# A cross-attention and FFN kernel with a state-space scan: new fixed orders for every engine, and half batch 6's ternary FFN divided around the last routed FFN

**Trace summary.** One profiled execution on the slowest core, in us unless ns is written; L12 is line 12 of the kernel. 1 busy time (PEld: TensorE's weight loads), 2 busy tenths in 40 slices (PEclk: granted clock), 3 DMA queues, 4 the chain that ended last, 5 costly groups with the idle time before them and its releaser, 6 DMA issues. The chain is left out here.

```text
span 1457.1 us, 17591 instructions
## 1 busy us (share of the span) xinstructions
PE 1040.1 (71%) x5789; PEld 674.5 (46%) x5789; DVE 1172.2 (80%) x1975; ACT 808.4 (55%) x1714; POOL 763.8 (52%) x451
## 2 busy tenths in 40 slices
...
DMA packets 20415, 44.31 MB, mean 30 GB/s; under 512 B 2090, under 2 KB 3626, under 8 KB 20324
## 3 DMA queue, kind: packets, MB, share of 16 engines
...
## 5 line engine op out<-in xcount | busy, mean ns | idle before, releaser
L1280 POOL TENSOR_TENSOR acc<-acc,dBu 128x1024 f32<-128x1024 f32 x128 | 315.0, 2461 | 211.7 <-DVE dBu L952 210.2
L1273 POOL TENSOR_TENSOR dBu<-du,bcs 128x1024 f32<-128x1024 f32 x128 | 308.0, 2411 | 182.6 <-DVE du L1009 99.1
L789 ACT ACTIVATE DA<-delta,negA 128x256 f32<-128x256 f32 x512 | 223.2, 468 | 123.8 <-DVE dBu L952 115.4
L1286 POOL TENSOR_TENSOR arena<-arena 128x256 f16<-128x256 f32 (+1 forms) x176 | 129.3, 735 | 253.9 <-ACT arena L867 253.7
L952 DVE TENSOR_TENSOR dBu<-DA,bcs 128x512 f32<-128x512 f32 x256 | 177.2, 692 | 28.5 <-DVE DA L947 2.3
L947 DVE TENSOR_TENSOR_SCAN DA<-DA,carry,dBu 128x256 f32<-128x256 f32 x256 | 178.2, 742 | 7.4 <-POOL dBu L1273 4.1
L947 DVE TENSOR_TENSOR_SCAN DA<-DA,dBu 128x256 f32<-128x256 f32 x256 | 162.8, 681 | 6.2 <-ACT DA L789 4.7
L1114 DVE SCALAR_TENSOR_TENSOR arena<-arena,GU 128x256 f32<-128x256 f32 (+1 forms) x176 | 72.8, 414 | 79.9 <-ACT arena L861 79.4
L867 ACT ACTIVATE arena<-arena 128x256 f16<-128x256 f32 (+1 forms) x176 | 71.9, 408 | 84.4 <-DVE arena L1118 83.9
L639 PE MATMUL GU<-tT,wg_sb 128*128 128x256 f16 x352 | 98.8, 281 | 18.7 <-DVE arena L1118 11.5
L644 PE MATMUL GU<-arena,w1q 128*128 128x256 f16 (+1 forms) x352 | 89.1, 289 | 17.6 <-DVE arena L1118 13.6
...
## 6 DMA issues: line engine op xcount, KB each, us to landing
...
```

The lines of the kernel that those rows point to most:

```text
L789: last = nc.scalar.activation(dA[j][:, i, :], delta[s % 2][:, e, :], ACT.Exp, scale=negA[:, e * DS + n:e * DS + n + 1])
L1273: nc.gpsimd.tensor_tensor(dBu[k % 3][:, :, :], du[:, :, :], b_row, ALU.mult).then_inc(dbu_ready, 1)
L1280: nc.gpsimd.tensor_tensor(acc[:, :, :], acc[:, :, :], dBu[k % 3][:, :, :], ALU.add)\
L1286: nc.gpsimd.tensor_tensor(pl[c % 3][0:m, :], pb[c % 3][0:m, :], ph[c % 3][0:m, :], ALU.subtract)\
```

**Old kernel.**

| what | value |
|---|---|
| time, median of 3 runs | 1458.06 us |
| profiled execution: time, span | 1459.05 us, 1457.1 us |
| busy: VectorE, TensorE, ScalarE, GpSimd | 1172.2, 1040.1, 808.4, 763.8 us |
| mean granted TensorE clock | 0.824 of full |
| VectorE busy in 200-300, 300-400, ... 1000-1100 us | 94.35, 93.50, 92.65, 85.54, 92.35, 87.56, 76.74, 90.13, 86.09 us |
| VectorE busy in 1100-1150, 1150-1200, 1200-1250 us | 40.30, 38.15, 45.19 us |
| end of the last state's work on VectorE (half batch 7) | about 1275.9 us |
| one pass of attention, 16 matmuls of L601: at 1285.04, at 1400.23 us | 9.43, 9.86 us |

**Reference program.**

```python
# x (4,512,512), ctx (4,512,256); everything below is four residual steps
x = x + ssm(ctx, z=layernorm(x))     # in_proj, conv of 4 taps, silu, x_proj -> dt,B,C;
                                     # delta = softplus(dt_proj); 16 states a channel:
                                     # state = state*exp(delta*A) + (delta*u)*B ;  y += C*state
                                     # y = (y + D*u) * silu(z)
x = x + routed_ffn(layernorm(x))     # h = x + rmsnorm(x) @ wv @ wo;  h + silu(h2@w_gate)*(h2@w_up) @ w_down
                                     # only for rows with sigmoid(x.w_router) > 0.5, else x      (FF = 1408)
x = x + cross(layernorm(x), ctx)     # softmax(q k^T) of ctx, 512x512 per batch, times layernorm(x)
x = x + ternary_ffn(layernorm(x))    # silu(x@w1q) * (x@w3q) @ w2q, weights in -s, 0, +s        (HID = 1365)
```

**Change tried.** Only the text of `ORDER` changes; each engine's list holds the same words as before (864 on TensorE, 1039 on ScalarE, 797 on VectorE, 440 on GpSimd, 84 on SyncE). Shown are the boundary between half batches 4 and 5, and the end.

```diff
@@ ORDER["PE"] @@
...
-        bc13/4 Fg6/3 Fd4/3 Fu6/3 Fd5/3 Fg7/3 bc14/4 Fu7/3 bdt/5 Fg8/3 Fd6/3 Fu8/3 Fd7/3 Fg9/3 bc15/4 Fu9/3 Fd8/3 Fg10/3
-        bc0/5 Fu10/3 bc1/5 Fd9/3 dl0/5 bc2/5 dl1/5 Fd10/3 y0/4 y1/4 c0/3 c1/3 xa0/3 xa1/3 q/5 a0/4 k/5 a1/4 e0/5 d0/3 d1/3
-        e1/5 t0/5 Lg0/3 e2/5 at0/4 t1/5 Lu0/3 e3/5 t2/5 Lg1/3 Lu1/3 Lg2/3 Lu2/3 at1/4 t3/5 Lg3/3 score/4 Lu3/3 Ld0/3 Lg4/3
...
-        c0/6 y1/7 c1/6 xa0/6 xa1/6 a0/7 a1/7 score/7 d0/6 d1/6 at0/7 Lg0/6 at1/7 Lu0/6 Lg1/6 Lu1/6 Lg2/6 Lu2/6 Ld0/6 Lg3/6
-        Lu3/6 h0/7 Lg4/6 h1/7 Lu4/6 Ld1/6 Lg5/6 Ld2/6 Lu5/6 Ld3/6 Lg6/6 Ld4/6 Lu6/6 Ld5/6 Lg7/6 Lu7/6 Ld6/6 Lg8/6 Lu8/6
-        Ld7/6 Lg9/6 Lu9/6 Ld8/6 Lg10/6 Lu10/6 Ld9/6 Fg0/7 Fu0/7 Ld10/6 Fg1/7 Fu1/7 Fd0/7 Fg2/7 Fd1/7 Fu2/7 Fg3/7 Fu3/7 Fd2/7
-        Fg4/7 Fd3/7 Fu4/7 Fg5/7 Fu5/7 Fd4/7 Fg6/7 Fd5/7 Fu6/7 Fg7/7 Fu7/7 Fd6/7 Fg8/7 Fd7/7 Fu8/7 Fg9/7 Fu9/7 Fd8/7 Fg10/7
-        Fd9/7 Fu10/7 Fd10/7 c0/7 c1/7 xa0/7 xa1/7 d0/7 d1/7 Lg0/7 Lu0/7 Lg1/7 Lu1/7 Lg2/7 Ld0/7 Lu2/7 Ld1/7 Lg3/7 Lu3/7
-        Ld2/7 Lg4/7 Lu4/7 Ld3/7 Lg5/7 Lu5/7 Ld4/7 Lg6/7 Lu6/7 Ld5/7 Lg7/7 Lu7/7 Ld6/7 Lg8/7 Lu8/7 Ld7/7 Lg9/7 Lu9/7 Ld8/7
-        Lg10/7 Lu10/7 Ld9/7 Ld10/7""",
...
+        Fg10/3 bc14/4 Fu10/3 bc15/4 Fd9/3 Fd10/3 bc0/5 bc1/5 e0/5 e1/5 c0/3 c1/3 xa0/3 bc2/5 xa1/3 y0/4 y1/4 t0/5 e2/5 t1/5
+        d0/3 a0/4 d1/3 a1/4 e3/5 at0/4 Lg0/3 Lu0/3 at1/4 score/4 t2/5 Lg1/3 t3/5 Lu1/3 Ld0/3 Lg2/3 xp0/6 Lu2/3 xp1/6 h0/4
+        Lg3/3 Ld1/3 Lu3/3 h1/4 Lg4/3 Ld2/3 Lu4/3 bc3/5 Lg5/3 Ld3/3 Lu5/3 bc4/5 bc5/5 Lg6/3 Ld4/3 Lu6/3 Ld5/3 Lg7/3 bdt/6
...
+        Fd10/6 y0/7 y1/7 c0/6 c1/6 xa0/6 xa1/6 a0/7 a1/7 score/7 d0/6 d1/6 at0/7 Lg0/6 at1/7 Lu0/6 Lg1/6 Lu1/6 Lg2/6 Lu2/6
+        Ld0/6 Ld1/6 Ld2/6 h0/7 h1/7 Fg0/7 Fu0/7 Fg1/7 Fu1/7 Fg2/7 Fd0/7 Fu2/7 Fd1/7 Fg3/7 Fd2/7 Fu3/7 Fg4/7 Fu4/7 Fd3/7
+        Fg5/7 Fd4/7 Fu5/7 Fg6/7 Fu6/7 Fd5/7 Fg7/7 Fd6/7 Fu7/7 Fg8/7 Fu8/7 Fd7/7 Fg9/7 Fd8/7 Fu9/7 Fg10/7 Fu10/7 Fd9/7 Lg3/6
+        Lu3/6 Fd10/7 Lg4/6 Lu4/6 Ld3/6 Lg5/6 Lu5/6 Lg6/6 Lu6/6 Ld4/6 Lg7/6 c0/7 Lu7/6 c1/7 Lg8/6 xa0/7 Lu8/6 xa1/7 Lg9/6
+        Ld5/6 Lu9/6 Ld6/6 Lg10/6 Ld7/6 Lu10/6 Ld8/6 d0/7 d1/7 Ld9/6 Ld10/6 Lg0/7 Lu0/7 Lg1/7 Lu1/7 Lg2/7 Ld0/7 Lu2/7 Ld1/7
+        Lg3/7 Lu3/7 Ld2/7 Lg4/7 Lu4/7 Ld3/7 Lg5/7 Lu5/7 Ld4/7 Lg6/7 Lu6/7 Ld5/7 Lg7/7 Lu7/7 Ld6/7 Lg8/7 Lu8/7 Ld7/7 Lg9/7
@@ ORDER["ACT"] @@
...
-        cN/3 c0/3 hR/4 c1/3 hN/4 exp0.0/5 exp0.1/5 q/5 a0/4 dR/3 k/5 dN/3 a1/4 exp1.0/5 e0/5 d0/3 exp1.1/5 d1/3 exp2.0/5
...
-        Ft9/6 bc15/7 exp14.0/7 Fh9/6 Ft10/6 exp14.1/7 exp15.0/7 Fh10/6 exp15.1/7 cR/6 cN/6 c0/6 c1/6 hR/7 hN/7 a0/7 a1/7
-        dR/6 dN/6 d0/6 d1/6 Lt0/6 Lt1/6 Lh0/6 Lt2/6 hmR/7 Lh1/6 Lt3/6 Lh2/6 h0/7 Lh3/6 h1/7 Lt4/6 Lh4/6 Lt5/6 Lh5/6 Lt6/6
-        Lh6/6 Lt7/6 Lh7/6 Lt8/6 Lh8/6 Lt9/6 Lh9/6 Lt10/6 Lh10/6 Ft0/7 Fh0/7 Ft1/7 Fh1/7 Ft2/7 Fh2/7 Ft3/7 Fh3/7 Ft4/7 Fh4/7
-        Ft5/7 Fh5/7 Ft6/7 Fh6/7 Ft7/7 Fh7/7 Ft8/7 Fh8/7 Ft9/7 Fh9/7 Ft10/7 Fh10/7 cR/7 cN/7 c0/7 c1/7 dR/7 dN/7 d0/7 d1/7
-        Lt0/7 Lh0/7 Lt1/7 Lh1/7 Lt2/7 Lh2/7 Lt3/7 Lh3/7 Lt4/7 Lh4/7 Lt5/7 Lh5/7 Lt6/7 Lh6/7 Lt7/7 Lh7/7 Lt8/7 Lh8/7 Lt9/7
...
+        Lt9/2 exp6.0/4 dl1/5 sp/5 Lh9/2 Lt10/2 bc6/4 Ft0/3 exp6.1/4 bc7/4 Lh10/2 bc8/4 Ft1/3 Fh0/3 q/5 Fh1/3 exp7.0/4 Ft2/3
...
+        Ft9/3 exp13.1/4 Fh9/3 bc14/4 Ft10/3 bc15/4 exp14.0/4 Fh10/3 exp14.1/4 bc0/5 exp15.0/4 exp15.1/4 bc1/5 cR/3 e0/5 cN/3
...
+        Fh8/6 bc14/7 exp14.0/7 Ft9/6 bc15/7 exp14.1/7 Fh9/6 Ft10/6 exp15.0/7 Fh10/6 exp15.1/7 cR/6 cN/6 c0/6 c1/6 hR/7 hN/7
+        a0/7 a1/7 dR/6 dN/6 d0/6 d1/6 Lt0/6 Lt1/6 Lh0/6 Lt2/6 hmR/7 Lh1/6 Lh2/6 h0/7 h1/7 Ft0/7 Fh0/7 Ft1/7 Fh1/7 Ft2/7
+        Fh2/7 Ft3/7 Fh3/7 Ft4/7 Fh4/7 Ft5/7 Fh5/7 Ft6/7 Fh6/7 Ft7/7 Fh7/7 Ft8/7 Fh8/7 Ft9/7 Fh9/7 Ft10/7 Fh10/7 Lt3/6 Lh3/6
+        Lt4/6 cR/7 Lh4/6 Lt5/6 cN/7 Lt6/6 Lh5/6 c0/7 Lh6/6 Lt7/6 c1/7 Lh7/6 Lt8/6 dR/7 Lh8/6 Lt9/6 dN/7 Lt10/6 Lh9/6 d0/7
+        Lh10/6 d1/7 Lt0/7 Lh0/7 Lt1/7 Lh1/7 Lt2/7 Lh2/7 Lt3/7 Lh3/7 Lt4/7 Lh4/7 Lt5/7 Lh5/7 Lt6/7 Lh6/7 Lt7/7 Lh7/7 Lt8/7
@@ ORDER["DVE"] @@
...
-        Fv4/3 S10.1/4 S11.0/4 Fv5/3 S11.1/4 S12.0/4 Fv6/3 S12.1/4 Fv7/3 S13.0/4 bdt/5 S13.1/4 bdt2/5 Fv8/3 S14.0/4 S14.1/4
-        Fv9/3 S15.0/4 S15.1/4 Fv10/3 head/4 ffend/3 y0/4 cA/3 y1/4 cB/3 hA/4 sp1/5 hB/4 sp2/5 xa0/3 du/5 edge/6 xa1/3 dA/3
-        S0.0/5 dB/3 S0.1/5 e0/5 S1.0/5 d0/3 t0/5 d1/3 e1/5 S1.1/5 t1/5 e2/5 S2.0/5 t2/5 at0/4 S2.1/5 e3/5 Lv0/3 gate/5 t3/5
...
-        xa0/6 xa1/6 dA/6 dB/6 score/7 d0/6 d1/6 at0/7 at1/7 hm1/7 Lv0/6 hmA/7 Lv1/6 hmB/7 Lv2/6 Lv3/6 h0/7 h1/7 Lv4/6 Lv5/6
-        Lv6/6 Lv7/6 Lv8/6 Lv9/6 Lv10/6 Fv0/7 l1end/6 Fv1/7 Fv2/7 Fv3/7 Fv4/7 Fv5/7 Fv6/7 Fv7/7 Fv8/7 Fv9/7 Fv10/7 ffend/7
-        cA/7 cB/7 xa0/7 xa1/7 dA/7 dB/7 d0/7 d1/7 Lv0/7 Lv1/7 Lv2/7 Lv3/7 Lv4/7 Lv5/7 Lv6/7 Lv7/7 Lv8/7 Lv9/7 Lv10/7 l1end/7""",
...
+        sp1/5 Lv10/2 sp2/5 Fv0/3 l1end/2 Fv1/3 S6.0/4 S6.1/4 Fv2/3 S7.0/4 S7.1/4 Fv3/3 S8.0/4 S8.1/4 Fv4/3 S9.0/4 S9.1/4
+        Fv5/3 S10.0/4 Fv6/3 S10.1/4 Fv7/3 S11.0/4 S11.1/4 Fv8/3 S12.0/4 S12.1/4 Fv9/3 S13.0/4 Fv10/3 S13.1/4 S14.0/4 ffend/3
+        S14.1/4 cA/3 e0/5 du/5 cB/3 e1/5 t0/5 S15.0/4 t1/5 S15.1/4 S0.0/5 S0.1/5 xa0/3 head/4 S1.0/5 xa1/3 y0/4 dA/3 y1/4
+        edge/6 hA/4 dB/3 e2/5 hB/4 S1.1/5 S2.0/5 t2/5 d0/3 S2.1/5 d1/3 e3/5 at0/4 gate/5 t3/5 Lv0/3 at1/4 score/4 hm1/4
+        hmA/4 Lv1/3 hmB/4 Lv2/3 conv0/6 h0/4 Lv3/3 h1/4 conv1/6 Lv4/3 S3.0/5 Lv5/3 u/6 S3.1/5 Lv6/3 S4.0/5 S4.1/5 Lv7/3
...
+        score/7 d0/6 d1/6 at0/7 at1/7 hm1/7 Lv0/6 hmA/7 Lv1/6 Lv2/6 hmB/7 h0/7 h1/7 Fv0/7 Fv1/7 Fv2/7 Fv3/7 Fv4/7 Fv5/7
+        Fv6/7 Fv7/7 Fv8/7 Fv9/7 Fv10/7 Lv3/6 ffend/7 cA/7 Lv4/6 cB/7 Lv5/6 Lv6/6 Lv7/6 xa0/7 xa1/7 dA/7 Lv8/6 dB/7 Lv9/6
+        Lv10/6 d0/7 d1/7 l1end/6 Lv0/7 Lv1/7 Lv2/7 Lv3/7 Lv4/7 Lv5/7 Lv6/7 Lv7/7 Lv8/7 Lv9/7 Lv10/7 l1end/7""",
@@ ORDER["POOL"] @@
...
-        add11/7 Fl8/6 dbu14/7 add12/7 Fl9/6 dbu15/7 Fl10/6 add13/7 add14/7 add15/7 x1a/7 Ll0/6 Ll1/6 Ll2/6 Ll3/6 Ll4/6 Ll5/6
-        Ll6/6 Ll7/6 Ll8/6 Ll9/6 Ll10/6 Fl0/7 Fl1/7 Fl2/7 Fl3/7 Fl4/7 Fl5/7 Fl6/7 Fl7/7 Fl8/7 Fl9/7 Fl10/7 Ll0/7 Ll1/7 Ll2/7
...
+        dbu14/7 Fl9/6 dbu15/7 add13/7 Fl10/6 add14/7 add15/7 x1a/7 Ll0/6 Ll1/6 Ll2/6 Fl0/7 Fl1/7 Fl2/7 Fl3/7 Fl4/7 Fl5/7
+        Fl6/7 Fl7/7 Fl8/7 Fl9/7 Fl10/7 Ll3/6 Ll4/6 Ll5/6 Ll6/6 Ll7/6 Ll8/6 Ll9/6 Ll10/6 Ll0/7 Ll1/7 Ll2/7 Ll3/7 Ll4/7 Ll5/7
+        Ll6/7 Ll7/7 Ll8/7 Ll9/7 Ll10/7""",
@@ ORDER["SP"] @@
...
         tern12/0 tern13/0 tern14/0 tern15/0 tern16/0 tern17/0 tern18/0 tern19/0 tern20/0 tern21/0 tern22/0 tern23/0 tern24/0
-        tern25/0 tern26/0 tern27/0 tern28/0 tern29/0 tern30/0 tern31/0 tern32/0 tern33/0 tern34/0 zload/2 store/0 x1load/2
-        ctxload/2 store/1 x1load/3 zload/4 store/2 x1load/4 ctxload/3 store/3 x1load/5 zload/6 store/4 x1load/6 store/5
+        tern25/0 tern26/0 tern27/0 tern28/0 tern29/0 tern30/0 tern31/0 tern32/0 tern33/0 tern34/0 zload/2 ctxload/2 store/0
+        x1load/2 store/1 x1load/3 zload/4 store/2 x1load/4 ctxload/3 store/3 x1load/5 zload/6 store/4 x1load/6 store/5
         x1load/7 store/6 store/7""",
...
```

More of the change, by code:

```diff
@@ L44 @@
     "PE": """
[L45 to L63, removed]
@@ L69 @@
[L69 to L83, removed]
@@ new lines @@
+        xp0/0 xp1/0 bdt/0 dl0/0 dl1/0 bc0/0 bc1/0 bc2/0 xp0/1 xp1/1 bc3/0 bdt/1 bc4/0 ws0/0 dl0/1 ws1/0 wvo0/0 dl1/1 wvo1/0
+        bc5/0 wvo2/0 bc6/0 q/1 wvo3/0 k/1 wvo4/0 bc7/0 bc8/0 bc9/0 bc10/0 tmean/0 bc11/0 bc12/0 bc13/0 bc14/0 bc15/0 bc0/1
+        bc1/1 e0/1 e1/1 t0/1 e2/1 t1/1 e3/1 bc2/1 y0/0 t2/1 y1/0 xp0/2 t3/1 xp1/2 a0/0 a1/0 at0/0 score/0 at1/0 bdt/2 dl0/2
+        dl1/2 bc3/1 h0/0 h1/0 bc4/1 Fg0/0 Fu0/0 Fg1/0 bc5/1 Fu1/0 Fg2/0 Fu2/0 Fd0/0 Fg3/0 Fd1/0 Fu3/0 Fd2/0 Fg4/0 bc6/1
+        Fu4/0 bc7/1 Fg5/0 Fd3/0 Fu5/0 bc8/1 Fg6/0 Fd4/0 Fu6/0 bc9/1 Fg7/0 Fd5/0 Fu7/0 Fg8/0 bc10/1 Fu8/0 Fd6/0 Fg9/0 bc11/1
@@ new lines @@
+        Fu9/0 Fd7/0 Fg10/0 Fu10/0 Fd8/0 bc12/1 Fd9/0 Fd10/0 bc13/1 bc14/1 c0/0 bc15/1 c1/0 xa0/0 bc0/2 xa1/0 bc1/2 bc2/2
+        y0/1 y1/1 xp0/3 d0/0 xp1/3 d1/0 bc3/2 a0/1 Lg0/0 a1/1 Lu0/0 at0/1 score/1 at1/1 Lg1/0 Ld0/0 Lu1/0 bc4/2 Lg2/0 bdt/3
+        Lu2/0 dl0/3 Lg3/0 Lu3/0 Ld1/0 Lg4/0 Ld2/0 Lu4/0 dl1/3 bc5/2 h0/1 h1/1 Lg5/0 Lu5/0 Lg6/0 Lu6/0 Ld3/0 Ld4/0 Lg7/0
+        Lu7/0 Ld5/0 q/3 Lg8/0 k/3 Lu8/0 Ld6/0 Lg9/0 Ld7/0 Lu9/0 bc6/2 Lg10/0 bc7/2 Lu10/0 Ld8/0 Fg0/1 Fu0/1 Ld9/0 Fg1/1
+        bc8/2 Fu1/1 Ld10/0 Fg2/1 bc9/2 Fu2/1 Fd0/1 Fg3/1 Fd1/1 Fu3/1 Fd2/1 Fg4/1 bc10/2 Fu4/1 Fg5/1 Fd3/1 Fu5/1 bc11/2 Fg6/1
@@ new lines @@
+        bc12/2 Fu6/1 Fd4/1 Fg7/1 Fd5/1 Fu7/1 Fd6/1 Fg8/1 bc13/2 Fu8/1 bc14/2 Fg9/1 Fd7/1 Fu9/1 Fd8/1 Fg10/1 bc15/2 Fu10/1
+        Fd9/1 bc0/3 Fd10/1 bc1/3 e0/3 e1/3 c0/1 c1/1 bc2/3 xa0/1 xa1/1 y0/2 y1/2 t0/3 e2/3 t1/3 d0/1 a0/2 d1/1 e3/3 a1/2
+        Lg0/1 Lu0/1 at0/2 t2/3 Lg1/1 t3/3 at1/2 score/2 Lu1/1 Ld0/1 Lg2/1 xp0/4 Lu2/1 Ld1/1 Lg3/1 xp1/4 Lu3/1 bc3/3 h0/2
+        Lg4/1 Lu4/1 Ld2/1 h1/2 bc4/3 Lg5/1 Lu5/1 bdt/4 Lg6/1 Ld3/1 Lu6/1 Ld4/1 Lg7/1 Ld5/1 Lu7/1 dl0/4 Lg8/1 Ld6/1 Lu8/1
+        Ld7/1 Lg9/1 dl1/4 Lu9/1 bc5/3 Lg10/1 bc6/3 Lu10/1 Ld8/1 Fg0/2 Fu0/2 Ld9/1 bc7/3 Fg1/2 Fu1/2 Ld10/1 Fg2/2 Fd0/2 Fu2/2
@@ new lines @@
```

(15 more changed lines are left out.)

253 lines of the change are left out of this document (128 added, 125 removed).

**Effect.** Run time went down by 3.1%.

The changed kernel took 1410.81 us (median of 4 runs, 1408.82 to 1415.37), the kernel before 1457.19 us beside it (4 runs). The ratio is 0.9688, with a 95% interval of 0.966 to 0.9715: 46.4 us, or 3.1%, faster.

What follows compares the result with a forecast made beforehand. The prediction took VectorE to bound the kernel up to the end of the scan and TensorE behind it. Gains of 26 us at the boundaries and 12 us at the end gave 1458 - 26 - 12 = 1420 us, range 1390 to 1454.

Steps and rivals of the forecast that it cites:

- making delta and du early: Up to the scan's end: delta early and du at state 14 let scans go on while head and norms wait for TensorE.
- 4 to 5 us at each of six boundaries, 26 us: Where half batches meet, up to the scan's end: estimated net gain of 4 to 5 us each, about 26 us.
- TensorE's density: At the six boundaries: TensorE, already busy 81 to 84 of 100 us, becomes tighter; counted within the net 4 to 5 us.
- new waits for the softmax: At the six boundaries: softmax steps, now in front of the last states, bring new waits; counted within the net 4 to 5 us.
- the way to a slower kernel that the prediction named: Late bc or down products hold VectorE back 8 us in each of six half batches: about 1468 us; slower, chance 0.11.
- 13 us of TensorE's idle time filled: Between the last two FFNs: eight chunks of the ternary FFN of half batch 6 fill those 13 us.
- 3 lost for the routed FFN's start: Half batch 7: three chunks no longer cover the copies of h and the routed FFN's first chunk, about 3 us lost.
- 2 gained by the clock: Behind the scan: TensorE's clock, 0.78 and 0.63 before, stays up for attention and first chunks, some 2 us gained.

**Why the prediction was right, and what in it was off.**

The main cause of the 46.4 us is twofold. Up to the last state of half batch 7 VectorE bounds the kernel, and the inputs of the next half batch's scan are now made while the scan before it still runs, so VectorE waits 27.6 us less there (163.9 to 136.3 us idle). Behind the last state the ternary FFN chunks of half batch 6 fill TensorE's waits and hold its clock up, which gives 18.9 us. With only the end of the lists changed the kernel took 1435.25 us against 1455.05; with only the part up to the last state changed, 1432.83.

**That VectorE bounds the first part, and that making delta and du early takes idle time from it.** Right. The time between the last product of one scan and the first scan of the next fell from 29.5 us to under 1 us at the boundary of half batches 4 and 5. With delta, du, q, k and the first softmax steps put back behind the boundary and all else as in the change, the kernel took 1447.43 us instead of 1410.81. Its last state then ended at 1283.2 us, later than in the kernel before (1275.1): without the early preparation the other new places cost 8 us. Whether the early preparation needs them was not run. The shares: du alone late 1422.97 us (12 us); q, k and softmax alone late 1415.15 us (4 us, inside the uncertainty); those two together 1426.99 us; so delta, which the scan's exponentials need, is the largest, 20 us by the medians and 25 by the ratios, on top of the other two.

**4 to 5 us at each of six boundaries, 26 us.** The sum was near (29.5 us in the profiled executions, 22.2 us in the run with that part alone), but the even share per boundary was not so, and that it came so near is in part luck, since 4 to 5 us was a guess between a good and a bad stretch. The end of the last state of half batches 0 to 7 moved by +25.4, -11.0, -18.9, -3.1, -4.5, -11.0, -10.7 and -29.5 us. Much of that is work changing places: VectorE's list now has 13 more steps of the ternary weights' preparation (`tern3` to `tern15`) ahead of the last state of half batch 0, which ends later for it while half batch 1 is 36 us shorter. VectorE's idle time is the better measure: from half batch 0 to 7 it went from 35.0, 10.9, 13.7, 12.4, 19.2, 27.7, 19.7 and 25.3 us to 35.7, 7.7, 8.7, 21.7, 12.6, 19.7, 12.8 and 17.3. Half batches 2 and 4 to 7 gained 5.0 to 8.0 us each, and half batch 3 gave 9.3 us back: 25.2 us less idle time in these six.

**What takes part of it back.** The prediction named TensorE's density and new waits for the softmax. Over the whole part TensorE did not hold VectorE back more: VectorE's waits for it fell from 37.1 to 32.2 us, those for the softmax (L1160 and L1164) from 7.4 to 4.8, and the scans' own waits for the exponentials and dBu from 13.0 to 5.4. So the way to a slower kernel that the prediction named, late bc or down products at every half batch, did not come about. In half batch 3 TensorE did take something back (waits for it 2.8 us before, 8.2 after). The new waits are others: VectorE waits longer for ScalarE's logarithm ahead of sp1, and for the `at` products, while the wait for the routed FFN's down products is gone. From the waits of VectorE ahead of the last state (us in total, times, longest), kernel before and then after:

```profile
DVE tmp L995 <- ACT lnw L774: 10.3, 3, 7.2
...
DVE x L1126 <- PE D L665: 7.7, 3, 4.0
...
DVE arena L1076 <- PE M L583: 3.6, 4, 1.2
```

```profile
DVE tmp L995 <- ACT lnw L774: 25.5, 6, 7.9
DVE arena L1076 <- PE M L583: 17.6, 8, 4.4
```

An effect that the prediction left out: VectorE's steps with two operands in SBUF grow where GpSimd works beside them. Lines of VectorE with busy us and mean ns, before and after:

```profile
L1009 DVE TENSOR_TENSOR du<-delta,xin 128x1024 f32<-128x1024 f32 x8 | 9.9, 1235 | 0.3 <-issue 0.3
L1003 DVE SCALAR_TENSOR_TENSOR delta<-delta,lnw 128x1024 f32<-128x1024 f32 x8 | 9.8, 1224 | 0.3
L1038 DVE TENSOR_TENSOR a<-acc,zst 128x1024 f32<-128x1024 f32 x8 | 9.8, 1220 | 1.8 <-POOL acc L1280 1.7
L1001 DVE TENSOR_TENSOR lnw<-lnw,tmp 128x1024 f32<-128x1024 f32 x8 | 9.7, 1218 | 0.1
```

```profile
L1003 DVE SCALAR_TENSOR_TENSOR delta<-delta,lnw 128x1024 f32<-128x1024 f32 x8 | 18.2, 2273 | 0.3
L1038 DVE TENSOR_TENSOR a<-acc,zst 128x1024 f32<-128x1024 f32 x8 | 17.3, 2169 | 0.0
L1001 DVE TENSOR_TENSOR lnw<-lnw,tmp 128x1024 f32<-128x1024 f32 x8 | 17.3, 2158 | 0.1
...
L1009 DVE TENSOR_TENSOR du<-delta,xin 128x1024 f32<-128x1024 f32 x8 | 15.9, 1982 | 0.0
```

39.2 us became 68.7: 20 of these 32 steps took over 1.4 us, and each of the 20 started while a GpSimd step was running, which before only one of the 32 did. Other lines shrank by about as much in sum, the convolution L974 from 62.5 to 54.5 us and L1085 from 19.2 to 13.6 the most, and of L974's 96 steps 9 instead of 17 now start under a GpSimd step. So VectorE's busy time stands still (1172.2 and 1170.5 us), and over the whole kernel the effect took nothing back. It does explain why du put back behind the boundary costs only 12 us: 34 us more idle time, 20 us less busy time.

**The end: 13 us of TensorE's idle time filled, 3 lost for the routed FFN's start, 2 gained by the clock, 12 in all.** The idle time was near: 13 - 3 = 10 us were forecast, and it is 12.0 us less behind the last state, with the loss at the routed FFN's start seen too (5.8 us idle in 1285-1305 us, against 2.7 us in 1310-1330 us before). The clock was the mis-sized term, 6.9 us instead of 2: so much did TensorE's busy time behind the last state fall with the same products. Between the last two FFNs the granted clock stood at 0.78, 0.71 and 0.63 in three stretches of 10 us before, and at 1.00 after; the 16 attention products alone went from 9.86 to 7.09 us. These are mixtures of full and half clock. Before, after 15.5 us at full clock in which TensorE was busy for only 9.14, two stretches ran at half clock:

```profile
1395.50:1405.70 10.20, 7.41 (x15) 3.98 (x16) 0.21 (x2) 2.71 (x4) 0.00 (x0) 0.50 0.01 2
1412.70:1422.80 10.10, 6.33 (x29) 4.72 (x30) 1.99 (x5) 4.67 (x7) 0.00 (x0) 0.50 0.00 0
```

At full clock these 13.7 us of work are about 6.9 us, which is the whole difference. So the end gave 18.9 us (19.8 as the only change), not 12. The Trainium skill's page "TensorE: Matmul & The Clock Gate", Part 1, says that the clock is either 1.2 or 2.4 GHz and that idling throttles it. This trace agrees: in the kernel before the same 8 products of L583 take 6.34 us at 1301.43 us, nearly all at half clock, and 3.45 at 1308.64 us, at full clock.

**The total, 1420 us in a range of 1390 to 1454.** The measured 1410.81 us lies within; most of the 9 us that were missed are the clock's at the end.
